# Dense rows' y bias as one number added by ScalarE's square, with the y weights reflected at setup

## The edit

The bias of y is a vector b over 128 columns. A Householder reflection H, made at setup, turns b into beta in every column, with beta = |b| / sqrt(128); the dense rows use the reflected y weights, whose squares' sum along the row is the same. ScalarE's square then adds beta as its bias operand (a column, `beta_q`), and the bias product covers only the 128 z columns of each block, 256 a half, and comes after the two weight products; the first weight product now starts the bank. `beta` is added to z by VectorE when it scales (`tensor_tensor` becomes `scalar_tensor_tensor`), and subtracted from z's bias at setup. The edge sweeps take the unreflected y weights from a tile of their own, `w_y`.

```diff
--- before.py
+++ after.py
@@ -152,12 +152,15 @@
         ones_f = sb("ones_f", [P, P])
         ones_b = sb("ones_b", [P, P], BF16)
         w_yz = sb("w_yz", [P, 2 * D])
+        w_y = sb("w_y", [P, D])
+        beta, beta_q, mirror = sb("beta", [P, 1]), sb("beta_q", [P, 1]), sb("mirror", [P, 4])
         w_m1 = sb("w_m1", [P, D])
         w_m2 = sb("w_m2", [P, D])
         w_ha = sb("w_ha", [P, D + 2 * H])
         w_h, w_a = w_ha[:, 0:D], w_ha[:, D:D + 2 * H]
 
-        bias_yz, bias_y, bias_c = [sb(name, [P, 4 * D], BF16) for name in ("bias_yz", "bias_y", "bias_c")]
+        bias_z = sb("bias_z", [P, 2 * D], BF16)
+        bias_y, bias_c = [sb(name, [P, 4 * D], BF16) for name in ("bias_y", "bias_c")]
 
 
         x_in = sb("x_in", [P, 4, J * D])
@@ -218,6 +221,7 @@
         src_b_landed, ge_made, look_made, found = sems("src_b_landed", 4), sem("ge_made"), sem("look_made"), sem("found")
         code_made, q_made_rows = sem("code_made"), sem("q_made_rows")
         masks_made, masks_chain = sem("masks_made"), sem("masks_chain")
+        norm_b_made, beta_made = sem("norm_b_made"), sem("beta_made")
         setup_dve, setup_pe, weights_ready = sem("setup_dve"), sem("setup_pe"), sem("weights_ready")
 
         x_loaded, out_stored = sems("x_loaded", 4), sems("out_stored", 4)
@@ -776,12 +780,12 @@
 
                     atleast(pe, out_ready, 2 * n + half - 1)
                     b = YZ_BANK + half
-                    pe.matmul(bank[0:parts, b, :], ones_b[:, 0:parts], bias_yz[:, :], start=True, stop=True)
                     for j in range(2):
                         r = (2 * half + j) * P
-                        mm = pe.matmul(bank[0:parts, b, j * 256:j * 256 + 256], x_t[:, k % 2, r:r + parts], w_yz[:, :],
-                                       start=False, stop=True, skip_group_check=True)
-                    mm.then_inc(yz_made, 1)
+                        pe.matmul(bank[0:parts, b, j * 256:j * 256 + 256], x_t[:, k % 2, r:r + parts], w_yz[:, :],
+                                  start=j == 0, stop=True, skip_group_check=True)
+                    pe.matmul(bank[0:parts, b, :].rearrange("p (j c) -> p j c", j=2)[:, :, D:2 * D], ones_b[:, 0:parts],
+                              bias_z[:, :], start=False, stop=True, skip_group_check=True).then_inc(yz_made, 1)
 
             def transpose4(b, buf):
                 for j in range(ST):
@@ -805,7 +809,7 @@
                 pe.matmul(bank[:, b + 1, :], ones_b[:, :], bias_c[:, :], start=True, stop=True)
                 for j in range(ST):
                     c = slice(j * P, (j + 1) * P)
-                    pe.matmul(bank[:, b, c], e_t[:, s % 2, c], w_yz[:, 0:D], start=False, stop=True, skip_group_check=True)
+                    pe.matmul(bank[:, b, c], e_t[:, s % 2, c], w_y[:, :], start=False, stop=True, skip_group_check=True)
                     mm = pe.matmul(bank[:, b + 1, c], e_t[:, s % 2, c], w_m1[:, :], start=False, stop=True,
                                    skip_group_check=True)
                 mm.then_inc(a2_made, 1)
@@ -870,7 +874,7 @@
                 pe.matmul(bank[:, 6, :], ones_b[:, :], bias_y[:, :], start=True, stop=True)
                 for j in range(ST):
                     c = slice(j * P, (j + 1) * P)
-                    pe.matmul(bank[:, 6, c], e_t[:, s % 2, c], w_yz[:, 0:D], start=False, stop=True, skip_group_check=True)
+                    pe.matmul(bank[:, 6, c], e_t[:, s % 2, c], w_y[:, :], start=False, stop=True, skip_group_check=True)
                     mm = pe.matmul(bank[:, 7, c], e_t[:, s % 2, c], w_m2[:, :], start=True, stop=True)
                 mm.then_inc(e2_made, 1)
 
@@ -1008,8 +1012,11 @@
 
         @block.scalar
         def _(act):
-            def mean_square(out1, in_, squares_to):
-                return nc.scalar.activation(squares_to, in_, ACT.Square, scale=float(D) ** -0.5, accum_out=out1)
+            act.wait_ge(norm_b_made, 1)
+            nc.scalar.activation(beta[:, :], mirror[:, 0:1], ACT.Sqrt, scale=1.0 / D).then_inc(beta_made, 1)
+
+            def mean_square(out1, in_, squares_to, bias=0.0):
+                return nc.scalar.activation(squares_to, in_, ACT.Square, scale=float(D) ** -0.5, bias=bias, accum_out=out1)
 
             def dense_stats(g):
 
@@ -1019,7 +1026,7 @@
                     act.wait_ge(yz_made, 2 * n + half + 1)
                     for j in range(2):
                         last = mean_square(q_z[0:parts, half, j:j + 1], bank[0:parts, YZ_BANK + half, j * 256:j * 256 + 256],
-                                           squares[0:parts, half, j, :])
+                                           squares[0:parts, half, j, :], beta_q[0:parts, :])
                     last.then_inc(stats_done, 1)
                     act.wait_ge(stats_done, 2 * n + half + 1)
 
@@ -1242,6 +1249,8 @@
                 dve.wait_ge(att_loaded, 32)
                 v_.tensor_scalar(att_blk[:, 0:H], head_mask, att_col[:, 0:1], None, ALU.mult)
                 v_.tensor_scalar(att_blk[:, H:2 * H], head_mask, att_col[:, 1:2], None, ALU.mult).then_inc(setup_dve, 1)
+                v_.scalar_tensor_tensor(junk[:, :], b_rows, ROOT_EPS * ROOT_EPS, b_rows, ALU.mult, ALU.mult,
+                                        accum_out=mirror[:, 0:1]).then_inc(norm_b_made, 1)
                 make_masks()
 
                 dve.wait_ge(setup_pe, 3)
@@ -1253,6 +1262,18 @@
                 centre(w_zy, w_zy, 3).then_inc(setup_dve, 1)
 
                 dve.wait_ge(setup_dve, 2)
+                dve.wait_ge(beta_made, 1)
+                v_.tensor_scalar(w_y[:, :], w_cx, ROOT_EPS, None, ALU.mult)
+                v_.tensor_scalar(beta_q[:, :], beta[:, :], float(D) ** -0.5, None, ALU.mult)
+                mask_step(v_.tensor_scalar(part[:, 0:D], b_rows, ROOT_EPS, beta[:, 0:1], ALU.mult, ALU.subtract))
+                v_.scalar_tensor_tensor(part[:, D:2 * D], w_y[:, :], 1.0, part[:, 0:D], ALU.mult, ALU.mult,
+                                        accum_out=mirror[:, 1:2])
+                mask_step(v_.scalar_tensor_tensor(part[:, 2 * D:3 * D], part[:, 0:D], 1.0, part[:, 0:D], ALU.mult, ALU.mult,
+                                                  accum_out=mirror[:, 2:3]))
+                mask_step(v_.tensor_scalar(mirror[:, 2:3], mirror[:, 2:3], TINY, -0.5, ALU.max, ALU.mult))
+                mask_step(v_.reciprocal(mirror[:, 3:4], mirror[:, 2:3]))
+                mask_step(v_.tensor_tensor(mirror[:, 1:2], mirror[:, 1:2], mirror[:, 3:4], ALU.mult))
+                mask_step(v_.scalar_tensor_tensor(w_yz[:, 0:D], part[:, 0:D], mirror[:, 1:2], w_y[:, :], ALU.mult, ALU.add))
                 v_.scalar_tensor_tensor(carry_from[:, :], bank[:, 1, 2 * P:3 * P], ends[:, 1:2], upper, ALU.is_equal, ALU.mult)
                 mask_step(v_.tensor_scalar(means[:, 0:1], ends[:, 0:1], 1.0, None, ALU.mult))
                 v_.tensor_scalar(tr[3], upper, -1.0, 1.0, ALU.mult, ALU.add)
@@ -1264,13 +1285,12 @@
 
                 v_.tensor_scalar(w_m1[:, :], bank[:, 2, 0:P], ROOT_EPS, None, ALU.mult)
                 v_.tensor_scalar(w_m2[:, :], bank[:, 2, P:2 * P], ROOT_EPS, None, ALU.mult)
-                v_.tensor_scalar(w_yz[:, 0:D], w_cx, ROOT_EPS, None, ALU.mult)
                 v_.tensor_copy(w_yz[:, D:2 * D], bank[:, 3, 0:P])
                 v_.tensor_copy(w_a[:, :], bank[:, 3, 2 * P:2 * P + 2 * H])
 
 
                 v_.tensor_scalar(part[:, 0:D], b_rows, ROOT_EPS, None, ALU.mult)
-                v_.tensor_copy(part[:, D:2 * D], bank[:, 3, P:2 * P])
+                v_.tensor_scalar(part[:, D:2 * D], bank[:, 3, P:2 * P], beta[:, 0:1], None, ALU.subtract)
                 mask_step(v_.tensor_scalar(part[:, 2 * D:3 * D], bank[:, 2, 2 * P:3 * P], ROOT_EPS, None, ALU.mult))
                 mask_step(v_.tensor_copy(piece, bias_f))
                 mask_step(v_.tensor_scalar(acc_b, piece, ident[:, 0:1], None, ALU.mult))
@@ -1279,11 +1299,10 @@
                 mask_step(v_.scalar_tensor_tensor(acc_b, piece, ident[:, 1:2], acc_b, ALU.mult, ALU.add))
                 mask_step(v_.tensor_tensor(bias_f, bias_rest, piece, ALU.subtract))
                 mask_step(v_.scalar_tensor_tensor(acc_b, bias_f, ident[:, 2:3], acc_b, ALU.mult, ALU.add))
-                for bias, blocks in ((bias_yz, (0, 1)), (bias_y, (0, 0)), (bias_c, (2, 2))):
-                    for c, m in enumerate(blocks):
-                        last = v_.tensor_copy(bias[:, :].rearrange("p (a c) -> p a c", a=2)[:, :, c * D:(c + 1) * D],
-                                              acc_b[:, m * D:(m + 1) * D].rearrange("p (u d) -> p u d", u=1
-                                                                                    ).to_broadcast([P, 2, D]))
+                for bias, m, times in ((bias_z, 1, 2), (bias_y, 0, 4), (bias_c, 2, 4)):
+                    last = v_.tensor_copy(bias[:, :].rearrange("p (a c) -> p a c", a=times),
+                                          acc_b[:, m * D:(m + 1) * D].rearrange("p (u d) -> p u d", u=1
```

(3 more changed lines are left out.)

## The computation

```python
def L0(x, src, dst):
    messages = concat([x[src], x[dst]]) @ W_msg + b_msg
    agg = segment_sum(messages, dst, N)
    return concat([x, agg]) @ W_upd + b_upd

def L1(x, src, dst):                       # every node also has a loop edge
    h = (x @ W.T).reshape(N, 4, 32)
    alpha = leaky_relu(sum(h * att_src)[src] + sum(h * att_dst)[dst], 0.2)
    e = softmax of alpha over the edges of one dst
    return segment_sum(h[src] * (e + 1), dst, N)

x = layernorm(x + L0(x, src, dst))
x = layernorm(x + L1(x, src, dst))
```

## The kernel as it stood

| what | value |
| --- | --- |
| time, median of 3 | 1268.57 us |
| the profiled execution's own time | 1272.48 us |
| span of the profile | 1270.8 us |
| TensorE (PE) busy | 1106.7 us, 87% |
| VectorE (DVE) busy | 1003.7 us, 79% |
| ScalarE (ACT) busy | 836.2 us, 66% |
| GpSimd (POOL) busy | 792.4 us, 62% |
| mean granted TensorE clock, share of full speed | 0.953 |
| TensorE busy in 100 to 300 us | 200.0 of 200 us |
| DVE and PE busy in 720 to 900 us | 159.8 and 167.1 of 180 us |
| POOL gathers L634: 0.95 us each, in a row 0.30 us apart | 4 a step |
| POOL gathers L675 and scatters L711: 1.00 us each, in a row 0.30 us apart | 4 a step |
| squares, L1012 on 256 columns | 784 x 381 ns, and 202 ns to read each sum |
| first step's transposes | start at 30.20 us, after 6.95 us in which PE waited for DVE's bias_c (L1284) |

### One profiled run, no edit

The page is one execution under the profiler, slowest core; times in us unless marked ns, Lnnn a source line. Parts: engine busy times, 40 slices in busy tenths (PEclk is TensorE's granted clock), DMA queues, the critical chain, the costliest instruction groups (busy, mean ns, idle before and its releaser), DMA issues.

```text
span 1270.8 us, 25558 instructions
## 1 busy us (share of the span) xinstructions
PE 1106.7 (87%) x6760; PEld 902.8 (71%) x6760; DVE 1003.7 (79%) x3865; ACT 836.2 (66%) x3416; POOL 792.4 (62%) x830
## 2 busy tenths in 40 slices
PE   2999999999999999999689998999719999999930
PEld 1888988988888888888567777788505665656510
DVE  5567777778888888888489988899797888888840
ACT  0566556565777777777468877888715777777730
POOL 5776666666566666553257767767303777677776
PEclk9999999999999999999789999999959999999975
DMA  3577767765677777676647766666506898888731
GB/s 87 168 222 210 213 213 211 213 210 171 228 235 235 233 235 233 218 235 218 208 146 206 202 193 205 196 196 198 160 33 210 269 293 279 284 282 288 248 125 43
DMA packets 158746, 262.26 MB, mean 206 GB/s; under 512 B 30208, under 2 KB 48007, under 8 KB 158603
## 3 DMA queue, kind: packets, MB, share of 16 engines
q1 hardware_dynamic: 130923, 221.60, 53.0%
q0 software_dynamic: 27680, 39.03, 12.0%
HBM read 143.36 MB, written 129.82 MB: 215 GB/s over the span
## 4 chain that ended last, share of the span: by engine, by line
PE 34%; DVE 28%; ACT 15%; issue 12%; POOL 8%; DMA 1%; SPq 0%; DVEq 0%; ACTq 0%; POOLq 0%
PE bank L782 11%; ACT squares L1012 7%; POOL out L711 6%; ACT squares_e L1012 4%; DVE rows L1545 4%; PE bank L809 4%; PE bank L808 3%; DVE delta L1434 3%; PE bank L779 3%; PE bank L788 3%; PE bank L767 3%; DVE bank L1368 3%; DVE out_st L1318 2%; DVE y_e L1442 2%; POOL out L720 2%
## 5 line engine op out<-in xcount | busy, mean ns | idle before, releaser
L782 PE MATMUL bank<-w_yz,x_t 128*128 128x256 f32 x1568 | 407.2, 383 | 0.0
L1012 ACT ACTIVATE squares<-bank 128x256 bf16<-128x256 f32 (+1 forms) x784 | 292.8, 381 | 100.9 <-PE bank L782 99.9
L782 PEld LDWEIGHTS bank<-w_yz,x_t 128*128 128x128 f32 x1568 | 300.6, 192 | 57.7 <-issue 1.1
L711 POOL DMA_INDIRECT out<-rows,dst_inner x196 | 196.4, 1002 | 117.7 <-issue 62.8
L675 POOL DMA_INDIRECT ring<-y_rows,q_i x196 | 196.2, 1001 | 117.5 <-DMA ring<-src_rows 60.9
L634 POOL DMA_INDIRECT ring<-in_x,heads_all x196 | 186.7, 953 | 120.8 <-PE bank L788 75.7
L634 POOL DMA_INDIRECT ring<-in_x,src_i x196 | 185.4, 946 | 91.3 <-issue 52.5
L1318 DVE TENSOR_TENSOR out_st<-bank,s_z 128x256 f32<-128x256 f32 x392 | 166.3, 424 | 13.4
L779 PE MATMUL bank<-bias_yz,ones_b 128*128 128x512 bf16 x392 | 150.1, 383 | 17.8 <-DVE out_st L1318 17.5
L1012 ACT ACTIVATION_READ_ACCUMULATOR squares<-bank 128x1 f32 (+1 forms) x784 | 158.7, 202 | 0.0
L1313 DVE RECIPROCAL s_z<-root_z 128x2 f32<-128x2 f32 x392 | 63.4, 162 | 120.3 <-ACT root_z L1027 119.3
(11 more groups left out here) (286 smaller groups left out, 2275.2 us busy)
## 6 DMA issues: line engine op xcount, KB each, us to landing
x_in<-in_x SPq DMA_DIRECT2D x195, 256.0 KB
out<-out_st SPq DMA_DIRECT2D x195, 256.0 KB
src_rows<-delta SPq DMA_DIRECT2D x49, 256.0 KB
y_rows<-y_e SPq DMA_DIRECT2D x49, 256.0 KB
node_rows<-node SPq DMA_DIRECT2D x49, 256.0 KB, 3.4
h_rows<-delta SPq DMA_DIRECT2D x49, 256.0 KB
ring<-src_rows SPq DMA_DIRECT2D x49, 256.0 KB, 4.4
ring<-node_rows SPq DMA_DIRECT2D x49, 256.0 KB, 4.4
```

The source lines that it names most:

```text
L711: pool.indirect_dma_start(out[:, :], bass.IndirectOffsetOnAxis(ap=dst_inner[0:early, t:t + 1], axis=0), rows[0:early, t, :], None, bounds_ ...
L782: mm = pe.matmul(bank[0:parts, b, j * 256:j * 256 + 256], x_t[:, k % 2, r:r + parts], w_yz[:, :], start=False, stop=True, skip_group_check ...
L1012: return nc.scalar.activation(squares_to, in_, ACT.Square, scale=float(D) ** -0.5, accum_out=out1)
```

## Measured

The edit cost 2.6% of the run time.

The changed kernel takes 1303.53 us (median of 8 runs, 1299.45 to 1307.04) against 1269.9 us (8 runs, 1268.05 to 1272.16): 1.0263 times the time before, interval 1.0242 to 1.0284. It is slower by 2.6%. (The 1268.57 us quoted ahead of the prediction is the median of the first 3 of those 8 runs.)

What follows compares the result with a forecast made beforehand. The prediction took TensorE as the limit in the first sweep, ScalarE and VectorE mostly in the second, VectorE in the third, GpSimd's scatters in the last. -10.5 + 1.5 - 0.5 + 2.5 - 1 = -8 us gave 1260.5 us, range 1253 to 1269.

Steps and rivals of the forecast that it cites:

- the sum itself: Whole kernel: first sweep -10.5, setup +1.5, second sweep -0.5, third +2.5, last -1, together -8 us, so 1260.5 us.
- the fused scaling on VectorE: Scaling of z becomes scalar_tensor_tensor with a column operand: an estimated 485 ns against 424, 0.12 us more a group.
- the setup: Ahead of the first product: a root on ScalarE and about eight small VectorE operations, partly hidden in a wait, plus 1.5 us.
- The first sweep: To about 300 us: TensorE is the limit, narrower bias products gain 0.22 us in each of 48 groups, minus 10.5 us.
- The second sweep: The chain passes mostly through ScalarE and VectorE, with TensorE now and then: minus 0.5 us.
- The third sweep: 59 groups, VectorE leads: fused scaling costs 7 us whole, GpSimd's gathers and relieved TensorE take much of it: plus 2.5 us.
- The last sweep: GpSimd's scatters need 5.2 us of a step of 5.3, so hardly anything can be won: minus 1 us.
- The strongest rival: Fused scaling costs its full 0.12 us in 147 groups outside the first sweep, 18 us: 1277 us; chance of slower 0.12.

## Afterwards

### Why the prediction was wrong

The prediction was 1260.5 us, 8 us faster, with a range to 1269 us; the time was 1303.5 us, 34 us slower. The lengths of the four sweeps over the edges (to about 300, 620, 910 and 1215 us) come from one profiled execution of each kernel.

**The main cause.** The dense squares on ScalarE took a column of 128 values as their bias in place of the constant 0.0, and each rose from 381 to 467 ns. Giving the constant back, and nothing else (which leaves beta out of the mean square), brought the changed kernel from 1303.5 to 1269.2 us; putting a column of zeros into the kernel before, and nothing else, took it from 1270.5 to 1298.2 us with the same 467 ns. The Trainium skill states this cost in "ScalarE: Activation LUTs", section "What ACT_TABLE_LOAD costs": each operand of one value per partition adds about 93 ns to an activation, against constants in the instruction. These runs agree, with 86 to 90 ns.

**The step that failed** is the sum itself: it has no term for ScalarE. It lists what the change adds as the fused scaling on VectorE (scaling and adding beta in one instruction) and the setup, and leaves the square out, which puts its new operand at nothing without a reason. The diff changed the square's form, and the profile before held rows from which the price could be estimated:

```profile
L1149 ACT ACTIVATE rows<-bank,shift,rstd 128x128 f32<-128x128 f32 x196 | 73.8, 461 | 18.3 <-DVE shift L1759 18.1 <-DMA src_rows<-rows 0.2
L1012 ACT ACTIVATE squares_e<-y_e 128x128 bf16<-128x128 f32 x196 | 58.1, 297 | 33.7 <-DVE y_e L1442 33.7
```

On 128 columns the edge squares with a constant bias took 297 ns, and the final normalisation, with a column each for scale and bias, 461 ns: 164 ns for two columns, or about 82 ns for one (an estimate, as the two also differ in function, source and output type). Times 784 squares that is 64 us of ScalarE's work. In the second sweep, where the squares led the chain of waits with 15.3%, all four of a group lie in the loop from one step to the next, so 40 groups x 0.33 us = 13 us was to be expected there; 14.2 us were measured there with the column alone put into the kernel before.

**The first sweep: right in the main.** The forecast was that TensorE is the limit and each narrower bias product saves it 0.11 us. TensorE alone was the limit there, and the product of half the columns holds it 0.11 us in place of 0.22. The sweep and the setup together gained 9.7 us against 9.0 foreseen (10.5 less 1.5). The setup was overpriced: the first step's transposes start 0.36 us later (30.56 against 30.20), since VectorE's new work mostly fell into a wait of 1.18 us for TensorE and six bias copies became three. The squares' column cost next to nothing in this sweep (292.9 us with it, 292.4 us with the constant given back): from 100 to 290 us of the changed kernel ScalarE is busy for 129.8 us of 190, under a TensorE that is never idle.

**The second sweep: minus 0.5 foreseen, plus 25.0 measured.** With the column and the fused scaling both taken out of the changed kernel, the sweep takes 321.9 us against 320.6 before: the narrow product brings nothing where ScalarE and VectorE lead. In the kernel before, the column alone costs 14.2 us in this sweep. Beside the narrow product it costs 23.8 us. In the changed kernel TensorE sits idle longer behind ScalarE and then runs at half speed for a while, as this piece of its timeline shows (start us, us, idle before it in brackets):

```profile
344.25 0.39 PE L878 MATMUL bank<-w_m,e_t 128*128 128x128 f32 x2
344.47 0.39 PE L877 MATMUL bank<-w_y,e_t 128*128 128x128 f32 x2
...
348.12 1.19 PE L894 MATMUL bank<-w_ha,x_t 128*128 128x136 f32 x8 [1.27 <-ACT x_t L1069]
350.21 0.38 PE L874 MATMUL bank<-bias_y,ones_b 128*128 128x512 bf16 x1 [0.90 <-DVE y_e L1461]
...
350.81 0.63 PE L878 MATMUL bank<-w_m,e_t 128*128 128x128 f32 x2
351.23 0.64 PE L877 MATMUL bank<-w_y,e_t 128*128 128x128 f32 x2
```

The same pairs start 0.22 us apart before the idle times of 1.27 and 0.90 us, and 0.42 us apart behind them: 2.4 and 1.2 GHz. Such idle times don't bring the fall each time. About 35 us later in the same kernel nearly the same two, 1.31 and 0.90 us, leave the clock up, and the pairs still start 0.22 us apart:

```profile
383.13 1.20 PE L894 MATMUL bank<-w_ha,x_t 128*128 128x136 f32 x8 [1.31 <-ACT x_t L1069]
385.23 0.38 PE L874 MATMUL bank<-bias_y,ones_b 128*128 128x512 bf16 x1 [0.90 <-DVE y_e L1461]
385.44 0.38 PE L877 MATMUL bank<-w_y,e_t 128*128 128x128 f32 x2
385.66 0.39 PE L878 MATMUL bank<-w_m,e_t 128*128 128x128 f32 x2
385.89 0.39 PE L877 MATMUL bank<-w_y,e_t 128*128 128x128 f32 x2
```

Widening the bias product of the changed kernel to 512 columns again took the sweep from 345.6 down to 337.7 us. The clock can make at most 5.4 of these 7.9 us: between 310 and 610 us the changed kernel lost 7.2 us of full-speed work to it, the widened one 1.8 us. The wait for the store of the h rows, which is issued behind the store of the dense output and which ScalarE's next copy into the same tile waits for, fell with it, from 16.8% to 8.6% of the chain of waits. That the narrow product is behind the extra loss is shown; how it divides between clock and store is not.

**The third sweep: plus 2.5 foreseen, plus 8.6 measured.** The fused scaling took 484 ns, as estimated (485), but nearly its whole price arrived: with the constant given back to the squares, it costs 6.1 us in this sweep and 2.1 us in the last, against the 7 us at most and 2.5 us expected of this sweep. That GpSimd's gathers and TensorE would absorb most of it was wrong. The column added 5.5 us, and the narrow product alone took 3.0 us off (291.5 to 288.5 us).

**The last sweep: minus 1 foreseen, plus 12.7 measured.** The forecast held that GpSimd's scatters leave hardly anything to win. That was so for the gain: the narrow product alone left the sweep at 301.1 us, against 300.4 before. It says nothing of a loss: the column costs 9.9 us and the fused scaling 2.1 us. The chain from 980 to 1180 us, before and after, shows the scatters (`POOL out L711`, 16.5%) giving way to the squares:

```profile
by line: issue 19.0%; POOL out L711 16.5%; ACT squares L1012 9.4%; ACT rows L1149 8.6%; DVE rows L1705 8.3%; DVE rows L1715 8.1%; DVE bn L1734 4.1%; PE bank L782 3.5%; DVE out_st L1318 3.4%; PE bank L984 2.7%; DVE s_z L1313 2.2%; ACT root_z
...
by line: issue 20.1%; ACT squares L1019 15.8%; DVE rows L1724 11.1%; DVE rows L1734 10.6%; ACT rows L1156 9.6%; DVE out_st L1337 5.4%; DVE bn L1753 5.1%; PE bank L785 3.2%; DVE s_z L1332 3.0%; ACT root_z L1034 2.8%; DVE rstd L1776 1.7%; DVE
```

**The other side.** The strongest rival named was the fused scaling in the path of all groups behind the first sweep, 18 us. It named the right shape, a dearer instruction after the first sweep, but on the wrong engine: with the fused scaling alone undone the kernel took 1296.3 us, 7 us less of the 34.

### What to carry to other kernels

Go through every instruction that a diff gives a new form, on every engine, and price it from a row of that form; an operand that was a constant and becomes a column is a new form, though it does the same arithmetic. In this kernel the TensorE saving was worth its time mainly where TensorE ends the waits, while the costs on ScalarE and VectorE were paid where those do: 9.7 us won in one sweep against three sweeps that lost. The narrow product alone, with beta left out of the square and the scaling, takes 1261.4 us, 9 us less than before; that kernel lacks the bias of y, so the gain could be had only by a way of adding beta that costs the other engines nothing.

### What the runs showed of the hardware

A bias column costs a square of 256 columns on ScalarE 86 ns (381 to 467 ns), also when it holds zeros. VectorE's `scalar_tensor_tensor` with a column operand on 256 columns takes 60 ns more than `tensor_tensor` (484 against 424 ns). TensorE fell to 1.2 GHz after idle times of 1.27 and 0.90 us with 1.19 us of work between them, and stayed at 2.4 GHz after 1.31 and 0.90 us with 1.20 us of work between them, both in the sweep in which it was busy for 0.89 of the time (267.0 of 300 us); what decided is not shown.
